# Reloading the transposed halves of x on another semaphore in a feed-forward stage

### What does this kernel compute?

```python
xn = _layernorm(x)
logits = xf @ W_router.T                      # xf = xn as rows of tokens; 8 experts
topk_p, topk_i = jax.lax.top_k(softmax(logits), 2)
w = sum(one_hot(topk_i, 8) * normalised(topk_p)[..., None], axis=1)
h = jnp.einsum('td,erd->ter', xf, lora_A)     # rank 16
lora_out = jnp.einsum('ter,eor,te->to', h, lora_B, w) * 2.0
base = xn @ W_base.T + b_base
x = x + attention(xn) + base + lora_out
```

### What does the change do?

A new semaphore `xt_used` is raised by the last matmul of base block 2 of each tile. The loads of the halves for tile n wait on it, where they waited on `acc_ok`, which the adapters' product of tile n-2 raises, in the midst of tile n-1. In tile 0 the blocks are taken in the order 0, 1, 2 instead of 2, 1, 0, and the signal `ar_ok`, on which the gates start, comes with the last pass of block 0. The transpose of the gates stands in the same place as before, written once.

```diff
@@ SyncE @@
             def load_xt(n, u):
                 if not before(n, 2):
-                    wait_alone(sp, acc_ok, n - 1, waited)
+                    wait_alone(sp, xt_used, n - 1, waited)
@@ TensorE, tile 0 @@
-                    for b in (2, 1, 0):
+                    for b in range(3):
                         mm = base_pass(0, b, k)
-                mm.then_inc(ar_ok, 1)
+                        if k == KT - 1 and b == 0:
+                            mm.then_inc(ar_ok, 1)
+                mm.then_inc(xt_used, 1)
@@ TensorE, the other tiles @@
                     base_products(u, 0).then_inc(ar_ok, 1)
                     base_products(u, 1)
                     adapters(n - 1, 1 - u)
-                    base_products(u, 2)
-                    turn_gates(n)
-                if before(n, 1):
-                    turn_gates(0)
+                    base_products(u, 2).then_inc(xt_used, 1)
+                turn_gates(n)
```

More of the change, by code:

```diff
@@ L1131, in feed_forward @@
         acc_ok = s.sem("acc_ok")
+        xt_used = s.sem("xt_used")
         out_ok = s.sem("out_ok")
```

### Where does the old version spend its time?

The page is one execution under the profiler, slowest core; times in us unless marked ns, Lnnn a source line. Parts: engine busy times, 40 slices in busy tenths (PEclk is TensorE's granted clock), DMA queues, the critical chain, the costliest instruction groups (busy, mean ns, idle before and its releaser), DMA issues. The chain is left out here.

```text
span 3639.7 us, 52332 instructions
## 1 busy us (share of the span) xinstructions
PE 3496.9 (96%) x19312; PEld 2387.9 (66%) x19312; DVE 2066.7 (57%) x3963; ACT 1377.4 (38%) x2618; POOL 1953.9 (54%) x611
## 2 busy tenths in 40 slices
PE   8999998788888899999999999999999999998999
PEld 6888886788888555555555555555555555547887
DVE  5444443222222677777777777777777777732111
ACT  2111111000000246566666665666666566660000
POOL 1222111111111368898889889888988898870000
PEclk9999999899999789999999999999999999999999
DMA  7545554333333312212211220221122022005655
GB/s 253 161 157 164 166 164 143 111 124 130 115 127 121 90 36 65 63 62 65 71 36 42 65 65 13 71 65 40 38 65 65 21 62 65 19 13 184 200 187 173
DMA packets 294578, 352.49 MB, mean 97 GB/s; under 512 B 52864, under 2 KB 206976, under 8 KB 294272
## 3 DMA queue, kind: packets, MB, share of 16 engines
q1 hardware_dynamic: 294400, 350.14, 31.7%
HBM read 202.22 MB, written 146.80 MB: 96 GB/s over the span
## 5 line engine op out<-in xcount | busy, mean ns | idle before, releaser
L860 POOL TENSOR_TENSOR p_probs<-p_probs 128x2048 f32<-128x2048 f32 (+3 forms) x474 | 1753.3, 3705 | 308.3 <-ACT p_probs L889 255.7
L1042 DVE TENSOR_REDUCE p_mx<-p_sm 128x1 f32<-128x512 f32 (+3 forms) x2240 | 1383.7, 668 | 342.5 <-PE p_sm L944 202.5
L889 ACT ACTIVATE p_probs<-p_st 128x512 f32<-128x512 f32 (+1 forms) x2240 | 1171.3, 587 | 710.8 <-PE p_st L968 436.5
L944 PE MATMUL p_sm<-p_k_st,p_q_st 96*128 96x512 f32 x1536 | 634.5, 433 | 1.6 <-DVE p_mx L1042 0.6
L968 PE MATMUL p_st<-p_q_st,p_k_st 98*128 98x512 f32 x1536 | 596.9, 417 | 3.5 <-ACT p_probs L889 2.4
L985 PE MATMUL p_o<-p_probs,p_v_st 128*32 128x512 f32 (+3 forms) x5120 | 584.0, 539 | 0.0
L944 PEld LDWEIGHTS p_sm<-p_k_st,p_q_st 96*128 96x128 f32 x1536 | 289.1, 192 | 316.5 <-DVE p_mx L1042 212.0
L968 PEld LDWEIGHTS p_st<-p_q_st,p_k_st 98*128 98x128 f32 x1536 | 286.9, 192 | 120.7 <-ACT p_probs L889 79.7
L94 PE MATMUL p_acc<-p_wb_hi,p_xt_hi 128*128 128x384 f32 (+1 forms) x768 | 273.7, 356 | 79.4 <-DMA p_xt_lo<-xt_halves 58.0
L222 POOL TENSOR_TENSOR p_rot<-p_by_cos,p_by_sin 128x1280 f32<-128x1280 f32 x32 | 94.7, 2959 | 471.8 <-DVE p_by_sin L374 471.8
L1182 POOL TENSOR_TENSOR p_res<-p_x,p_bias 128x1024 f32<-128x1024 f32 x32 | 77.2, 2414 | 482.4 <-DMA rest_rows<-p_res 458.7
(11 more groups left out here) (94 smaller groups left out, 3827.4 us busy)
## 6 DMA issues: line engine op xcount, KB each, us to landing
p_q_st<-q_halves SPq DMA_DIRECT2D x192, 256.0 KB, 4.6
p_x<-in_L_attn_hidden_states SPq DMA_DIRECT2D x64, 512.0 KB, 6.0
xt_halves<-p_xt_hi SPq DMA_DIRECT2D x32, 512.0 KB, 5.1
xt_halves<-p_xt_lo SPq DMA_DIRECT2D x32, 512.0 KB, 5.7
q_halves<-p_f_hi SPq DMA_DIRECT2D x32, 512.0 KB, 3.3
q_halves<-p_f_lo SPq DMA_DIRECT2D x32, 512.0 KB, 4.1
p_xt_hi<-xt_halves SPq DMA_DIRECT2D x32, 512.0 KB, 4.1
p_xt_lo<-xt_halves SPq DMA_DIRECT2D x32, 512.0 KB, 5.4
```

Source lines behind the costliest of these rows:

```text
L860: pool.tensor_tensor(total, total, probs[:, t % NP, :, q0:BANK], ALU.add).then_inc(add_ok, 1)
L889: act.activation(out, src, ACT.Exp, scale=SM_SCALE).then_inc(p_ok, 1)
L944: mm = pe.matmul(sm[:, at, :], queries(h0), k_st[u][0:MROW, x * BANK:(x + 1) * BANK], start=True, stop=True)
L1042: dve.tensor_reduce(out, src, AX.X, ALU.max).then_inc(piece_used, 1)
```

### What were the times without the change?

| | before |
|---|---|
| time, median of 3 runs | 3634.36 us (3634.18 to 3636.24) |
| the profiled execution's own time, and its span | 3641.6 us, 3639.7 us |
| busy: TensorE, VectorE, GpSimd, ScalarE | 96%, 57%, 54%, 38% |
| matmuls of the feed-forward stage that read the halves of x | first at 646.3 us, last at 1192.4 us |
| landing of a load of the high half, the low half (median) | 4.1 us, 5.4 us |
| VectorE in one tile: from the copy of the logits to the gated values | 661.12 to 664.92 us, 3.8 us |
| VectorE in one tile: adding the accumulators to the result | 2.52 to 3.81 us after 1000 us, 1.3 us |

### What was predicted before the run?

TensorE was taken to bound the feed-forward stage; 58.0 us of waiting, 27 us of clock loss and about 1 us from tile 0 sum to 86 us, from 3634 to 3548, set at 3550 us, range 3540 to 3572.

### What happened to the run time?

New time over old: 0.9777, so faster.

| | before | after |
|---|---|---|
| time, median of 4 runs each in this comparison | 3635.3 us (3634.18 to 3636.24) | 3553.7 us (3552.54 to 3557.27) |
| ratio after / before | | 0.9777, 95% interval 0.976 to 0.9794 |
| span of the profiled execution | 3639.7 us | 3555.4 us |
| last matmul that reads the high half of x in the feed-forward stage | 1192.4 us | 1106.6 us |
| TensorE's granted clock over the whole span | 0.978 | 0.984 |

The kernel is 2.2% faster, 81.6 us by the medians. All of it comes from the feed-forward stage: its last matmul on the high half of x starts 85.8 us earlier, and 1.5 us of that is lost again by the end of the span (3639.7 - 1192.4 is 2447.3 us behind it before, 3555.4 - 1106.6 is 2448.8 us after). The spans differ by 84.3 us and the medians by 81.6 us because the profiled execution before was 6.3 us above its median and the one after 3.6 us above.

What follows compares the result with a forecast made beforehand.

Steps and rivals of the forecast that it cites:

- a small allowance: Feed-forward stage: the step from the summed 3548 us to the likeliest 3550 us, as the next ring may take some back.
- The wait for the late low half: Feed-forward tiles: TensorE waits 30 times for the low half of x, 58.0 us in all, and all of it goes.
- The clock, low in the first passes behind a stop in some tiles: Feed-forward loop: low clock after a stop costs about 0.9 us a tile, 27 us over 30 tiles, and goes too.
- TensorE's own work: Each feed-forward tile: three base blocks of 4.2 us, adapters of 1.41 and a transpose of about 0.2, together 14.2 us.
- Tile 0's earlier signal for the gates: Feed-forward stage, tile 0: the earlier signal gives about 1 us.
- The ring of store, add, routing and sum: Each feed-forward tile: next limit, 13.5 us, about 14 with hand-overs, hardly below 14.2; may take back a few tenths.
- to slow to 17 us: Strongest way to no gain: store lands 3 us later, 17 us a tile, time near 3636; within 0.2% given 0.04.
- The expectation that the store lands sooner: Feed-forward tiles: the result's store lands sooner without two half loads just ahead; if not, a few tenths per tile stay.

### Why was the prediction right?

**The main cause.** Before, the loads of the next tile's transposed halves of x were issued only 3.9 us ahead of the end of the current tile's matmuls, and the low half took 5.4 us to land, with its own issue 0.5 us later. TensorE, which is the engine that sets the time of this stage, stood still for about 2.2 us in each of 30 tiles, 65 us in all. In 12 of these tiles it then ran its next passes at the low clock, and the first of the three base blocks took 5.9 us instead of 4.4 us, 19 us in all. With the signal raised by the last base product of tile n-2, almost a whole tile (13.9 of 14.22 us) covers the landing. No such wait is left, the granted clock in the loop is 1.00 instead of 0.96, and the time fell from 3635.3 to 3553.7 us. With the signal alone moved, and tile 0 left in its old order, the kernel took 3554.76 us, so the rest of the diff has no visible part in it. With the loads moved the other way, 1.9 us later, by putting them behind the result's store, the wait grew by 2.0 us a tile and the kernel took 3735.87 us, beside 3639.94 us for the kernel before.

**The sum.** The prediction said 3550 us (3540 to 3572) and a gain of 86 us before a small allowance. Measured were 81.6 us by the medians and 84.3 us by the spans of the profiles. In the profiles this stage itself gained about 86 us, and 1.5 us was lost behind it, for which no run shows a cause. Point by point:

- *The wait for the late low half, put at 58.0 us from the list of TensorE's waits.* The mechanism holds, the size was a little low. From the start of the last product ahead of the stop to the first behind it, it was 2.20 us on average, and it is 0.03 us after the change: 2.17 us a tile, 65 us over 30 tiles. With ten extra matmuls put into the wait and the loads as late as before, a tile took 16.35 us against 14.22 us without the late load, which gives 2.13 us a tile. The list counts idle time from the modelled end of the matmul before (1.88 us in one tile), and so leaves out its 0.27 us; the distance from start to start (2.15 us in that tile) is what counts.
- *The clock, low in the first passes behind a stop in some tiles, put at 0.9 us a tile and 27 us as the remainder.* It was 0.64 us a tile, 19 us, by the length of the first base block. It fell on 12 of 30 tiles: distances from one tile to the next were 17.8 to 18.3 us in 12 of 29 cases and 16.1 to 16.9 us in the others. The run with the extra matmuls, in which the wait stayed nearly as it was, took 3619.6 us beside 3639.94 us, 20.3 us less. The remainder was also rounded down: 17.08 less 14.2 and 1.93 is 0.95 us, 28 us. The errors of the two terms cancel, since the clock's term was worked out as what the wait left over: 58 and 27 us were forecast, 65 and 19 us were found, and the sums are 85 and 84 us. So that the total came out right does not show that the split was right.
- *TensorE's own work, put at 14.2 us a tile.* It was 14.22 us, and it is the bound now: the engine is busy for all of 288 us out of 288 us.
- *Tile 0's earlier signal for the gates, put at 1 us.* The wait for its gates fell from 3.9 to 2.8 us.
- *The ring of store, add, routing and sum, put at 13.5 to 14 us and feared to take a few tenths a tile, or to slow to 17 us.* It took nothing: each tile takes the 14.22 us of TensorE's own work. The expectation that the store lands sooner, with the two loads no longer just ahead of it, was right: a median of 2.8 us instead of 5.9 us. With that the ring is near 10.3 us (2.8 + 2.4 + 3.8 + 1.3), 4 us under the tile. But this is no cause of the gain: in the kernel before, the routing waited for TensorE's first base block and not for the add in all 25 tiles from 712 to 1139 us, and with the store issued ahead of the loads there it landed in 3.0 us too, and the kernel was 96 us slower.

**How much lead is enough.** With the loads released at the end of the next tile's first block, 4.2 us later than in the change, the kernel took 3556.94 us (0.9772 of before, interval 0.9756 to 0.9789), against 0.9777 for the change. So loads that are issued 9.5 us ahead of their use, against landing times of about 4 to 6 us, do as well as loads issued 13.9 us ahead. No run shows how much less would do.

The Trainium skill, "TensorE: Matmul & The Clock Gate", section "HAM oscillation — how this bites in real kernels", describes a loop that waits for a DMA in each tile and then starts every tile at the low clock, with half of the low stretch lost on top of the waiting. The traces here agree in kind: stopping costs more than the stop. How often it happened depended on the stop: at 2.2 us only 12 of 30 tiles paid for it, 0.64 us a tile on average; at 4.2 us, with the loads behind the store, 29 of 30 did, 2.0 us on average.

### What carries over to other kernels?

Tie the reload of a buffer to the last instruction that reads that buffer, not to a later product that happens to signal already; then compare the time from that signal to the next use with the landing time. Here, once the wait was gone, more lead brought nothing. A short wait on a saturated TensorE is worth more than its row in the list of waits says: here a row of 58 us stood for about 84 us of time (65 of stops and 19 of low clock). Work out the bound from the distances between starts in one tile's own work, and look at the next ring of waits before trusting the sum. Split a loss into its terms by measuring each one; a term that is worked out as the remainder takes on the error of the others.

### What did the runs show of the hardware?

- The clock's loss is not in proportion to the wait. Going from about 2.2 to 4.2 us of stop in a tile of 14.2 us of work took the granted clock in the loop from 0.96 to 0.87, and the loss from 0.64 to 2.0 us a tile. Passes of 392 columns start 0.33 us apart at the low clock (1.2 GHz) and 0.175 us apart at the high one (2.4 GHz).
- Matmuls whose result nothing reads, ten of 384 columns in each wait on operands already in SBUF, kept the clock at 1.00 and brought 20.3 us back, with the loads released by the same signal as before.
- Landing times follow what is ahead in the queue. The 512 KB store took 5.9 us right behind the two loads of 512 KB, and 2.8 us in the kernel after, 3.0 us with only the order of the two swapped, where they come later; the two loads, for their part, were a little faster when spread out (5.4 to 4.6 us for the low half).
